# Slot loop of a mixture-of-experts stage: the copy of the transposed rows moved from VectorE to ScalarE

## The chip, the core and the metric

One core of a Trainium2 chip runs the whole program. The metric is the device time of one execution in microseconds, the median of several runs. The engines are TensorE (PE; its weight loads are shown apart as PEld), VectorE (DVE), ScalarE (ACT), GpSimd (POOL) and SyncE (SP), each with its own queue of instructions that it works off in order; semaphores connect them.

## What is computed

The input is 32 sequences of 64 tokens with 128 features, 2048 tokens in all. Two layers follow each other, each of a gated cross-attention and a gated feed-forward part; layer 0 has softmax attention with 16 heads and a mixture of experts, layer 1 a gated cell with exponential decays and a feed-forward part with quantised activations and a convolution. The change lies in the mixture of experts:

```
logits = xf @ Wr
probs = softmax(logits)
topk_p, topk_i = top_k(probs, 2)
gate = topk_p / sum(topk_p), scattered to (tokens, 8)
routed = 0
for e in range(8):
    h = new_gelu(xf @ Wfc[e] + bfc[e]) @ Wproj[e] + bproj[e]
    routed = routed + h * gate[:, e:e+1]
out = shared + routed
```

Each token goes to two of eight experts with 128 -> 512 -> 128 features, all in fp32; a shared expert sees every token.

## The kernel before

The program has three stages, with a barrier of all engines between them: `attention`, `experts` and `cell_and_feed_forward`. Only `experts` is touched.

In `experts` the rows of all chosen token-expert pairs lie in DRAM, sorted by expert into tiles of 128 rows, called slots. After the shared expert is through, a loop works on NS = 39 such tiles. For tile j:

- SyncE loads the tile's rows into `xs` (L1062), far ahead.
- TensorE transposes them (`transpose_slots`, L1179) into PSUM bank j % 2.
- VectorE copies the transposed rows out of PSUM into `xsT`, a ring of three (`slots_transposed`, L1366).
- VectorE copies the weights of the tile's expert, 1156 columns, from `w_all` into `w_now`, also a ring of three (`weights_of`, L1361). The number of the expert is read from memory into a register of VectorE (`expert_of`, L1356).
- TensorE runs the four up matmuls into bank 2 + j % 2 (`up_slots`, L1186).
- ScalarE applies Gelu with a bias, four activations of 128 columns, into `hs` (L1121). The table load for Gelu stands at the head of this loop.
- TensorE runs the four down matmuls into bank 6 + j % 2 (`down_slots`, L1196).
- VectorE adds the bias of the second projection and writes the result over `xs` (`result`, L1372).
- GpSimd scatters the result to its place in DRAM (L1100).

When all 39 scatters have landed, SyncE loads the results back (L1069); the barrier follows, and then the third stage begins by adding the results to the tokens (L2021).

Each fp32 matmul shows as two records in the trace, so four matmuls are x8. The order is written out by hand, engine by engine. TensorE has, in round j: transpose of j+2, up of j+1, down of j. VectorE has in round j: the copy of the transposed rows of j+2, then in four steps the destinations of a group of tiles if j is one of 0, 3, 7, 13, 21, 30 (`destinations`, L1388 to L1391), then one preparation step for the third stage, then the result of j and the weights of j+3. The preparation steps are in rounds 4 to 11 the centred values (L1278), in 12 to 17 the parts of a bias (L1312 to L1322), in 18 a scale, in 19 to 24 the ternary weights (L1297 to L1303), in 25 to 28 the weights by tap (L1419, L1306). Ahead of the loop VectorE makes the weights of tiles 0, 1 and 2 and then copies the transposed rows of tiles 0 and 1.

The waits that matter: the up matmuls of j wait for `xsT` of j, for `w_now` of j and for Gelu of j-2; the copy of the transposed rows of j waits for their transpose and for the up matmuls of j-3; the weights of j wait for the down matmuls and the result of j-3.

Of the kernel before, what the change touches and what calls it, by code (L numbers as in the profile page):

```python
# [23 lines left out]
ACT = mybir.ActivationFunctionType  # L24
# [4 lines left out]
P = 128  # L29
# [15 lines left out]
NS = 2 * T + E - 1  # L45
# [30 lines left out]
def ge(eng, sem, value):  # L76

    if value > 0:
        eng.wait_ge(sem, value)
# [16 lines left out]
def in_turn(eng, sem):  # L96


    count = 0

    def one(instruction):
        nonlocal count
        count += 1
        instruction.then_inc(sem, 1)
        eng.wait_ge(sem, count)
        return count
    return one
# [883 lines left out]
def experts(nc, b):  # L991
# [9 lines left out]
    with ExitStack() as ctx:  # L1001
        def sb(name, shape, dt=F32):
            return ctx.enter_context(nc.sbuf_tensor(name, shape, dt))

        s = Semaphores()
# [6 lines left out]
        bank, X, lg, ident, tg, w_all, gate, rank, earlier = (  # L1012
            b.bank, b.X, b.lg, b.ident, b.tg, b.w_all, b.gate, b.rank, b.earlier)
# [26 lines left out]
        xsT = sb("xsT", [P, 3, P])  # L1040
# [7 lines left out]
        @block.sync  # L1048
        def _(sp):

            sp.wait_ge(s.clear_from, 1)
            for e in range(E):
                row = sp.value_load(clear_i[0:1, e:e + 1], min_val=0, max_val=(E * REGION - 1) * P)
                sp.dma_start(b.slots_x[bass.ds(row, P), :], b.zero_rows[:, :]).then_inc(s.cleared, 16)
            sp.wait_ge(s.tile_no, 2)
            sp.wait_ge(b.rest_cleared, 16)
            sp.wait_ge(s.cleared, 16 * E)
            sp.wait_ge(b.scattered, 16 * 2 * T)
            for i in range(len(x_in)):
                for j in range(CUTS[i], CUTS[i + 1]):  # L1060
                    block_no = sp.value_load(from_i[0:1, j:j + 1], min_val=0, max_val=E * REGION)
                    sp.dma_start(xs[:, j, :], b.slots_x[bass.ds(block_no * P, P), :]).then_inc(x_in[i], 16)  # L1062

            sp.wait_ge(s.y_out, 16 * NS)
            yd = b.tokens_y.rearrange("(t p k) d -> k p t d", p=P, k=2)
            for g in range(4):
                r = slice(4 * g, 4 * g + 4)
                for k, to in enumerate(tokens_results(b)):
                    sp.dma_start(to[:, r, :], yd[k][:, r, :]).then_inc(b.back_in[g], 16)  # L1069
# [33 lines left out]
        @block.scalar  # L1103
        def _(act):
            act.wait_ge(b.bias_done, 1)
            act.wait_ge(b.early_up, EARLY_UP)
            for i in range(NBLK):
                for c in range(NC):
                    ge(act, s.up_mm, NC * i + c + 1 - EARLY_UP)
                    ge(act, s.dn_mm, i - 1)  # L1110
                    act.activation(h[:, i % 2, c, :], bank[4 + c if i == 0 else c][:, :], ACT.Gelu_apprx_tanh,
                                   bias=w_all[:, E, W_B + c:W_B + c + 1]).then_inc(s.gelu, 1)
            act.wait_ge(s.dif, 1)
            act.activation(ex[:, :, :], dif[:, :, :], ACT.Exp).then_inc(s.ex, 1)

            for j in range(NS):
                act.wait_ge(s.s_up, j + 1)
                act.wait_ge(s.w_copy, j + 1)
                ge(act, s.s_dn, j - 1)
                for c in range(NC):  # L1120
                    mm = act.activation(hs[:, j % 2, c, :], bank[2 + j % 2][:, P * c:P * c + P], ACT.Gelu_apprx_tanh,  # L1121
                                        bias=w_now[:, j % 3, W_B + c:W_B + c + 1])
                mm.then_inc(s.s_gelu, 1)

        @block.tensor
        def _(pe):
# [85 lines left out]
        def _(dve):  # L1212
# [62 lines left out]
            def centred_values(i):  # L1275

                r, q = slice(S * (i % 2), S * (i % 2) + S), slice(4 * (i // 2), 4 * (i // 2) + 4)
                dve.tensor_tensor(b.v1[r, q, :, i % 2, 0:DH], b.ctx_tok[r, q, :].rearrange("p t (h d) -> p t h d", h=H1),  # L1278
                                  v_sum[r, q, :].unsqueeze(3).to_broadcast([S, 4, H1, DH]), ALU.subtract)
# [8 lines left out]
            def ternary_scales():  # L1288
                dve.wait_ge(s.total_mm, 1)
                prep(dve.tensor_scalar(b.w_mean[:, :], bank[4][:, 0:2], 1.0 / (D * HID), QMIN, ALU.mult, ALU.max))  # L1290
                prep(dve.reciprocal(b.w_scale[:, :], b.w_mean[:, :]))
# [4 lines left out]
            def rounded(w, tern, scale):  # L1296
                prep(dve.tensor_scalar(tern, w, scale, ROUND, ALU.mult, ALU.add))  # L1297
# [4 lines left out]
            def at_most(tern):  # L1302
                prep(dve.tensor_scalar_min(tern, tern, 1.0))  # L1303
# [5 lines left out]
            def split_bias(part):  # L1309

                if part == 0:
                    prep(dve.tensor_copy(b.b3[0:1, :], b.conv_b_row[:, :]))  # L1312
                if part == 1:
                    prep(dve.tensor_tensor(b.b_rest[:, 0, :], b.conv_b_row[:, :], b.b3[0:1, :], ALU.subtract))
                if part == 2:
                    prep(dve.tensor_copy(b.b3[32:33, :], b.b_rest[:, 0, :]))
                if part == 3:
                    prep(dve.tensor_copy(b.b_rest[:, 1, :], b.b3[32:33, :]))
                if part == 4:
                    prep(dve.tensor_tensor(b.b_rest[:, 1, :], b.b_rest[:, 0, :], b.b_rest[:, 1, :], ALU.subtract))  # L1320
                if part == 5:
                    prep(dve.tensor_copy(b.b3[64:65, :], b.b_rest[:, 1, :]))  # L1322
# [32 lines left out]
            def expert_of(j):  # L1355
                return dve.value_load(tile_i[0:1, j:j + 1], min_val=0, max_val=E - 1)  # L1356
# [3 lines left out]
                ge(dve, s.y, j - 2)  # L1360
                dve.tensor_scalar_mul(w_now[:, j % 3, :], w_all[:, bass.ds(e, 1), :].rearrange("p a n -> p (a n)"), 1.0).then_inc(s.w_copy, 1)  # L1361

            def slots_transposed(j):
                dve.wait_ge(s.xs_mm, j + 1)
                ge(dve, s.s_up, j - 2)
                dve.tensor_copy(xsT[:, j % 3, :], bank[j % 2][:, 0:P]).then_inc(s.xs_copy, 1)  # L1366

            def result(j):
                dve.wait_ge(s.s_dn, j + 1)
                dve.wait_ge(s.w_copy, j + 1)  # L1370
                dve.wait_ge(s.xs_mm, j + 1)
                dve.tensor_tensor(xs[:, j, 0:D], bank[6 + j % 2][:, 0:D], w_now[:, j % 3, W_BP:W_BP + D], ALU.add).then_inc(s.y, 1)  # L1372
# [4 lines left out]
            for j in range(3):  # L1377
                weights_of(j, expert_of(j))
            e = expert_of(3)
            slots_transposed(0)  # L1380
            slots_transposed(1)
            to_step = in_turn(dve, s.to_steps)

            def destinations(g):

                r = slice(CUTS[g], CUTS[g + 1])
                dve.wait_ge(x_in[g], 16 * (r.stop - r.start))
                to_step(dve.tensor_tensor(to_f[:, r], xs[:, r, SECOND], tile_e[:, r], ALU.is_equal))  # L1388
                to_step(dve.tensor_tensor(to_f[:, r], to_f[:, r], xs[:, r, TO], ALU.add))
                to_step(dve.tensor_copy(to_i[:, r], to_f[:, r]))  # L1390
                dve.tensor_tensor(to_i[:, r], to_i[:, r], unused[:, r], ALU.bitwise_or).then_inc(s.to, 1)  # L1391

            for j in range(NS):
                if j + 2 < NS:
                    slots_transposed(j + 2)
                if j in CUTS:
                    destinations(CUTS.index(j))
                if j == 4:
                    dve.wait_ge(s.made, 9)
                if 4 <= j < 12:  # L1400
                    centred_values(j - 4)
                if 12 <= j < 18:
                    split_bias(j - 12)
                if j == 18:
                    ternary_scales()
                if j == 19:
                    rounded(w1, t1, b.w_scale[:, 0:1])
                if j == 20:
                    at_least(t1)
                if j == 21:  # L1410
                    at_most(t1)
                if j == 22:
                    rounded(w2, t2, b.w_scale[:, 1:2])
                if j == 23:
                    at_least(t2)
                if j == 24:
                    at_most(t2)
                if j == 25:
                    prep(dve.tensor_scalar_mul(b.tap_scale[:, :, :], b.conv_w_sb[:, :, :], b.w_mean[:, 0:1]))  # L1419
                if 26 <= j < 26 + TAPS:  # L1420
                    with_tap(j - 26)
                result(j)
                if j + 3 < NS:
                    weights_of(j + 3, e)
                if j + 4 < NS:
                    e = expert_of(j + 4)
# [891 lines left out]
```

## Time and profile before

| | |
|---|---|
| median of 3 runs | 383.02 us (382.94 to 383.24) |
| the profiled execution, its own time | 380.4 us |
| its span, first to last instruction | 378.7 us |
| PE busy, PEld busy | 82%, 60% of the span |
| DVE, ACT, POOL busy | 70%, 50%, 52% |
| mean granted TensorE clock | 0.919 |
| costliest groups of the slot loop | L1186 PE 45.6 us, L1121 ACT 44.6, L1196 PE 41.4, L1361 DVE 29.7, L1372 DVE 11.3, L1366 DVE 11.3 |

Busy time is the union of an engine's instructions; matmuls are pipelined and their ends are modelled, so the starts of weight loads tell more of TensorE's pace than its busy share. A wait is put down to the semaphore that came last. The clock is given as a share of full speed.

### The profile page before, as it was taken

The page shows a single profiled execution, that of the slowest core. Times are in us where ns is not written, and L with a number is a line of the kernel's source. Part 1 is how long each engine was busy: PE and PEld are TensorE (multiplying, and loading weights), DVE is VectorE, ACT ScalarE, POOL GpSimd, SP SyncE. Part 2 cuts the span into 40 slices and gives each one's busy share as a digit, 9 for nine tenths or more (in the row PEclk, how much of TensorE's full clock was granted, in tenths as well). Part 3 has the DMA queues.
Part 4 walks back from the last instruction along what each step waited for, and adds up shares of the span by engine and source line. Part 5 has one row for each costly group of instructions (what it writes and reads, how often), then busy time and mean ns, then how long its engine had stood idle before and what let it go on. Part 6 is the DMA issues. An engine that isn't in the chain of part 4 may idle for free. (4 is left out here: it accounts for less than half of the span.)

```text
span 378.7 us, 8796 instructions
## 1 busy us (share of the span) xinstructions
PE 309.3 (82%) x2906; PEld 225.4 (60%) x2906; DVE 265.4 (70%) x821; ACT 187.8 (50%) x479; POOL 197.4 (52%) x239
## 2 busy tenths in 40 slices
PE   1769999788639969799999999136498999999985
PEld 1547787566326668798888999135266344454342
DVE  4457988989525945588888885077648996866843
ACT  1468888686124420454554655031166466573332
POOL 4596576148857781044454555218989834322400
PEclk9989999999968987699999999855589999999999
DMA  4999200001101312233101000340000000000102
GB/s 118 215 333 269 76 2 3 2 10 38 38 14 56 108 42 61 59 90 86 54 26 35 28 29 31 90 134 0 1 2 0 3 1 2 1 29 2 29 0 57
DMA packets 35319, 20.57 MB, mean 54 GB/s; under 512 B 9490, under 2 KB 32954, under 8 KB 35274
## 3 DMA queue, kind: packets, MB, share of 16 engines
q1 hardware_dynamic: 32570, 15.57, 16.5%
q0 software_dynamic: 2272, 4.24, 3.5%
q8 instruction: 24, 0.39, 0.4%
q10 hardware_dynamic: 432, 0.20, 0.2%
q14 instruction: 21, 0.17, 0.1%
HBM read 14.12 MB, written 6.33 MB: 54 GB/s over the span
## 5 line engine op out<-in xcount | busy, mean ns | idle before, releaser
L1100 POOL DMA_INDIRECT tokens_y<-xs,to_i x39 | 40.2, 1031 | 56.4 <-DVE xs L1372 53.0
L1121 ACT ACTIVATE hs<-bank,w_now 128x128 f32<-128x128 f32 x156 | 44.6, 368 | 39.2 <-PE bank L1186 37.2
L1186 PE MATMUL bank<-xsT,w_now 128*128 128x128 f32 x312 | 45.6, 291 | 6.3 <-DVE xsT L1366 6.1
L1186 PEld LDWEIGHTS bank<-xsT,w_now 128*128 128x128 f32 x312 | 39.5, 198 | 11.1 <-DVE xsT L1366 10.6
L1886 PE MATMUL bank<-f_w1T,f_xs 128*64 128x512 f32 x192 | 44.7, 600 | 0.4 <-ACT f_xs L1668 0.3
L1196 PE MATMUL bank<-w_now,hs 128*128 128x128 f32 x312 | 41.4, 276 | 0.3 <-ACT hs L1121 0.3
L174 POOL DMA_INDIRECT slots_x<-x2n,slot_i x32 | 32.5, 1015 | 14.3 <-issue 8.7
L1196 PEld LDWEIGHTS bank<-w_now,hs 128*128 128x128 f32 x312 | 38.2, 193 | 0.5 <-ACT hs L1121 0.5
L1361 DVE TENSOR_SCALAR w_now<-w_all 128x1156 f32 x39 | 29.7, 763 | 8.4 <-DVE xs L1372 7.7
L1537 POOL TENSOR_SCALAR w_all<-w_all,dim_head 128x512 f32<-128x512 f32 x16 | 25.8, 1627 | 3.2 <-ACT w_all L1629 3.2
L1681 ACT ACTIVATE f_hs<-bank 128x512 f32<-128x512 f32 x16 | 9.6, 598 | 34.1 <-PE bank L1888 31.2
L836 DVE TENSOR_REDUCE smx<-bank 128x8 f32<-128x512 f32 x32 | 21.2, 684 | 6.7 <-PE bank L695 6.5
L1886 PEld LDWEIGHTS bank<-f_w1T,f_xs 128*64 128x64 f32 x192 | 12.9, 136 | 20.1 <-issue 18.8
L529 ACT ACTIVATE pt<-bank 128x512 f32<-128x512 f32 x32 | 18.9, 596 | 10.7 <-PE bank L710 10.5
L710 PE MATMUL bank<-ident,pr 128*128 128x128 f32 x128 | 20.0, 281 | 3.5 <-ACT ctxT L500 2.9
L524 ACT ACTIVATE pr<-pr 128x512 f32<-128x512 f32 x32 | 20.0, 626 | 4.3 <-DVE pr L841 4.3
L841 DVE TENSOR_TENSOR pr<-bank,smx 128x512 f32<-128x512 f32 x32 | 21.3, 683 | 0.5 <-DVE x2n L167 0.2
L1139 PE MATMUL bank<-w_all,h 128*128 128x128 f32 x128 | 16.6, 294 | 3.3 <-DVE X L1338 3.3
L1139 PEld LDWEIGHTS bank<-w_all,h 128*128 128x128 f32 x128 | 16.2, 209 | 4.6 <-issue 4.6
L710 PEld LDWEIGHTS bank<-ident,pr 128*128 128x128 f32 x128 | 14.2, 144 | 5.5 <-issue 3.2
L1131 PE MATMUL bank<-xT,w_all 128*128 128x512 f32 x26 | 14.4, 710 | 3.7 <-PEq L93 3.7
L1544 POOL TENSOR_TENSOR m_scaled<-m_hv,row 128x256 f32<-128x256 f32 x8 | 6.1, 758 | 21.0 <-ACT m_hv L1656 21.0
(304 smaller groups left out, 708.8 us busy)
## 6 DMA issues: line engine op xcount, KB each, us to landing
xs<-slots_x SPq DMA_DIRECT2D x39, 65.0 KB, 1.9
w_all<-in_L_ffn_Wfc SPq DMA_DIRECT2D x8, 256.0 KB, 5.8
w_all<-in_L_ffn_Wproj SPq DMA_DIRECT2D x8, 256.0 KB, 5.5
X<-in_x SPq DMA_DIRECT2D x4, 256.0 KB, 4.4
ctx_tok<-in_ctx SPq DMA_DIRECT2D x4, 256.0 KB, 5.0
xT<-tokens_y SPq DMA_DIRECT2D x4, 256.0 KB, 4.6
x2n<-tokens_y SPq DMA_DIRECT2D x4, 256.0 KB, 5.3
out_x<-X SPq DMA_DIRECT2D x3, 256.0 KB, 2.3
```

The source lines that it names most:

```text
L174: pool.indirect_dma_start(b.slots_x, bass.IndirectOffsetOnAxis(ap=b.slot_i[:, t, k:k + 1], axis=0), b.x2n[:, t, :], None).then_inc(b.scatt ...
L710: mm = pe.transpose(bank[2 + r % 2][:, P * bi:P * bi + P], pr[:, u % 2, r, bi, :], ident[:, :])
L836: dve.tensor_reduce(smx[:, r, :], bank[4 + r][:, :].rearrange("p (i k) -> p i k", k=S), AX_X, ALU.max).then_inc(s.smax, 1)
L841: dve.tensor_tensor(pr[:, u % 2, r, :, :].rearrange("p b (a k) -> p (b a) k", k=S), bank[4 + r][:, :].rearrange("p (i k) -> p i k", k=S), ...
L1100: pool.indirect_dma_start(b.tokens_y, bass.IndirectOffsetOnAxis(ap=to_i[:, j:j + 1], axis=0), xs[:, j, 0:D], None, bounds_check=2 * TOK - ...
L1121: mm = act.activation(hs[:, j % 2, c, :], bank[2 + j % 2][:, P * c:P * c + P], ACT.Gelu_apprx_tanh, bias=w_now[:, j % 3, W_B + c:W_B + c + 1])
L1139: mm = pe.matmul(bank[6 + i % 2][:, D * t:D * t + D], h[:, i % 2, c, P * t:P * t + P], w_all[:, E, W_DN + D * c:W_DN + D * c + D], start=c ...
L1186: mm = pe.matmul(bank[2 + j % 2][:, P * c:P * c + P], w_now[:, j % 3, W_UP + P * c:W_UP + P * c + P], xsT[:, j % 3, :], start=True, stop=True)
L1196: mm = pe.matmul(bank[6 + j % 2][:, 0:D], hs[:, j % 2, c, :], w_now[:, j % 3, W_DN + D * c:W_DN + D * c + D], start=c == 0, stop=c == NC - 1)
L1361: dve.tensor_scalar_mul(w_now[:, j % 3, :], w_all[:, bass.ds(e, 1), :].rearrange("p a n -> p (a n)"), 1.0).then_inc(s.w_copy, 1)
L1537: pool.tensor_scalar_mul(qm[:, h, r], xT[:, r], b.dim_head[:, h:h + 1]).then_inc(s.qm, 1)
L1886: pe.matmul(bank[4 + t % 2][S * b2:S * b2 + S, :], xs[:, 2 * t + b2, tap:tap + S], w1T[:, tap, :], start=tap == 0, stop=False)
```

## The change

`slots_transposed` moves from VectorE's program to ScalarE's. There it is a plain Copy activation of the same 128 x 128 fp32 elements from the same PSUM bank into the same ring, with the same two waits and the same semaphore at its end. ScalarE has the copies of tiles 0 and 1 ahead of the loop, and in round j the copy of j+2 behind the four activations of j. On VectorE the copies are left out and everything else keeps its order.

```diff
@@ ScalarE @@
+            def slots_transposed(j):
+                act.wait_ge(s.xs_mm, j + 1)
+                ge(act, s.s_up, j - 2)
+                act.activation(xsT[:, j % 3, :], bank[j % 2][:, 0:P], ACT.Copy).then_inc(s.xs_copy, 1)
+
+            slots_transposed(0)
+            slots_transposed(1)
             for j in range(NS):
                 act.wait_ge(s.s_up, j + 1)
                 act.wait_ge(s.w_copy, j + 1)
...
                 mm.then_inc(s.s_gelu, 1)
+                if j + 2 < NS:
+                    slots_transposed(j + 2)
@@ VectorE @@
-            def slots_transposed(j):
-                dve.wait_ge(s.xs_mm, j + 1)
-                ge(dve, s.s_up, j - 2)
-                dve.tensor_copy(xsT[:, j % 3, :], bank[j % 2][:, 0:P]).then_inc(s.xs_copy, 1)
...
             for j in range(3):
                 weights_of(j, expert_of(j))
             e = expert_of(3)
-            slots_transposed(0)
-            slots_transposed(1)
...
             for j in range(NS):
-                if j + 2 < NS:
-                    slots_transposed(j + 2)
                 if j in CUTS:
                     destinations(CUTS.index(j))
```

ScalarE, from the end of the shared expert into the slot loop, as the difference of the two orders (line numbers with a plus are those of the changed program; L1114 is an Exp for the gates, L1119 the copy, L1128 Gelu):

```order
 L1114 ACT_TABLE_LOAD
 L1114 ACTIVATE ex<-dif 128x128
-L1121 ACT_TABLE_LOAD
-L1121 ACTIVATE hs<-bank,w_now 128x128 x156
+L1119 ACTIVATE xsT<-bank 128x128 x2
+L1128 ACT_TABLE_LOAD
+L1128 ACTIVATE hs<-bank,w_now 128x128 x4
+L1119 ACTIVATE xsT<-bank 128x128
+L1128 ACTIVATE hs<-bank,w_now 128x128 x4
+L1119 ACTIVATE xsT<-bank 128x128
```

Two copies now stand ahead of the one table load, and then a copy stands behind every four activations.

VectorE before, in rounds 4 and 5 (ISA and TENSOR_LOAD rows are the register work for the expert's number; `v` is the tile of centred values):

```order
L1366 COPY xsT<-bank 128x128
L1278 TENSOR_TENSOR v<-ctx_tok,v_sum 64x16x32
L1372 TENSOR_TENSOR xs<-bank,w_now 128x128
L1361 ISA
L1361 TENSOR_SCALAR w_now<-w_all 128x1156
L1356 TENSOR_LOAD tile_i
L1356 ISA x2
L1366 COPY xsT<-bank 128x128
L1278 TENSOR_TENSOR v<-ctx_tok,v_sum 64x16x32
L1372 TENSOR_TENSOR xs<-bank,w_now 128x128
```

VectorE now, in the same rounds (L1287, L1376, L1370 and L1365 are the former L1278, L1372, L1361 and L1356):

```order
L1287 TENSOR_TENSOR v<-ctx_tok,v_sum 64x16x32
L1376 TENSOR_TENSOR xs<-bank,w_now 128x128
L1370 ISA
L1370 TENSOR_SCALAR w_now<-w_all 128x1156
L1365 TENSOR_LOAD tile_i
L1365 ISA x2
L1287 TENSOR_TENSOR v<-ctx_tok,v_sum 64x16x32
L1376 TENSOR_TENSOR xs<-bank,w_now 128x128
```

The copy is gone from between the weights and the centred values; nothing else has moved.

## Rows read from the trace of the kernel before

**Rows 1.** Timeline, head of the slot loop: start us, us, engine, line, operation, count, idle before.

```profile
149.91 0.67 PE L1179 MATMUL bank<-ident,xs 128*128 128x128 f32 x2
...
151.32 2.26 DVE L1361 TENSOR_SCALAR w_now<-w_all 128x1156 f32 x3 [0.76 <-issue]
152.16 1.28 ACT L1121 ACT_TABLE_LOAD   x1 [16.85 <-DVE w_now L1361]
153.50 0.48 DVE L1366 COPY xsT<-bank 128x128 f32<-128x128 f32 x2
153.83 1.78 PEld L1186 LDWEIGHTS bank<-xsT,w_now 128*128 128x128 f32 x8 [3.66 <-DVE xsT L1366]
...
155.95 1.14 ACT L1121 ACTIVATE hs<-bank,w_now 128x128 f32<-128x128 f32 x4 [2.50 <-PE bank L1186]
```

**Rows 2.** Busy us by stretch: PE, PEld, DVE, ACT, POOL, PEclk, DMA share, GB/s.

```profile
159.54:234.04 74.50, 71.49 (x598) 67.05 (x597) 61.59 (x152) 40.04 (x140) 36.28 (x35) 1.00 0.17 48
```

**Rows 3.** Timeline, TensorE's weight loads in tiles that nothing holds.

```profile
224.28 0.97 PEld L1196 LDWEIGHTS bank<-w_now,hs 128*128 128x128 f32 x8
...
227.18 0.97 PEld L1186 LDWEIGHTS bank<-xsT,w_now 128*128 128x128 f32 x8
228.07 0.97 PEld L1196 LDWEIGHTS bank<-w_now,hs 128*128 128x128 f32 x8
```

**Rows 4.** Waits, weight loads 150-240 us and VectorE 160-234: total us, times, longest.

```profile
PEld bank L1186 <- DVE xsT L1366: 10.6, 20, 3.7
...
DVE xsT L1366 <- issue: 1.0, 3, 0.4
```

**Rows 5.** Timeline, VectorE in two tiles with centred values.

```profile
179.38 0.76 DVE L1361 TENSOR_SCALAR w_now<-w_all 128x1156 f32 x1 [0.21 <-DVE xs L1372]
180.10 0.29 DVE L1366 COPY xsT<-bank 128x128 f32<-128x128 f32 x1
180.31 0.67 DVE L1278 TENSOR_TENSOR v<-ctx_tok,v_sum 64x512 f32<-64x512 f32 x1
...
182.19 0.29 DVE L1366 COPY xsT<-bank 128x128 f32<-128x128 f32 x1
182.51 0.69 DVE L1278 TENSOR_TENSOR v<-ctx_tok,v_sum 64x512 f32<-64x512 f32 x1
...
183.72 0.76 DVE L1361 TENSOR_SCALAR w_now<-w_all 128x1156 f32 x1 [0.21 <-DVE xs L1372]
```

**Rows 6.** Groups by line: shapes, count, then busy us, mean ns, idle before.

```profile
L1366 DVE COPY xsT<-bank 128x128 f32<-128x128 f32 x39 | 11.3, 291 | 3.9 <-PE bank L1179 2.5 <-issue 1.0
```

**Rows 7.** Timeline, VectorE in a tile that nothing holds.

```profile
225.48 0.29 DVE L1372 TENSOR_TENSOR xs<-bank,w_now 128x128 f32<-128x128 f32 x1 [0.29 <-PE bank L1196]
225.99 0.77 DVE L1361 TENSOR_SCALAR w_now<-w_all 128x1156 f32 x1 [0.21 <-DVE xs L1372]
```

**Rows 8.** Timeline, VectorE in round 7, first destination step and what follows the fourth.

```profile
173.00 0.16 DVE L1388 TENSOR_TENSOR to_f<-xs,tile_e 128x6 f32<-128x6 f32 x1
...
173.85 0.69 DVE L1278 TENSOR_TENSOR v<-ctx_tok,v_sum 64x512 f32<-64x512 f32 x1
```

**Rows 9.** Groups by line, 160 to 234 us: the step of round 21.

```profile
L1303 DVE TENSOR_SCALAR tern<-tern 128x512 f32<-128x512 f32 x2 | 0.8, 418 | 0.0
```

**Rows 10.** Timeline, ScalarE in the attention stage: a Copy from PSUM (L559), an Exp.

```profile
24.20 0.28 ACT L559 ACTIVATE wT<-bank 128x128 f32<-128x128 f32 x1
24.36 0.64 ACT L524 ACTIVATE pr<-pr 128x512 f32<-128x512 f32 x1
```

**Rows 11.** Busy us by stretch, the columns of rows 2: the clock as the loop begins.

```profile
156.00:157.00 1.00, 1.00 (x7) 1.00 (x7) 0.73 (x5) 1.00 (x4) 0.00 (x0) 0.50 0.06 17
...
158.00:159.00 1.00, 1.00 (x12) 1.00 (x11) 0.15 (x1) 1.00 (x4) 0.00 (x0) 1.00 0.33 83
```

**Rows 12.** Timeline, behind the loop: first load of results, first step of the cell.

```profile
241.80 0.39 SPq L1069 DMA_DIRECT2D xT<-tokens_y  x1
...
248.91 0.61 DVE L2021 SCALAR_TENSOR_TENSOR X<-xT,gate,X 128x128 f32<-128x128 f32 x2
```

## The prediction

> **What bounds the kernel now.** I read the stretches first, then the waits in the slot loop, then its order of time. The slot loop takes 39 tiles of 128 rows; its first up matmuls load at 153.83 us [rows 1]. The stretch from 159.54 to 234.04 us begins and ends with a load of down matmuls, the second tile's and the 37th's: 35 tiles in 74.50 us, **2.13 us each**, with TensorE's clock granted in full [rows 2]. What could a tile take? Where nothing holds TensorE, the down matmuls of three tiles in a row load at 224.28, in between, and at 228.07 us: 1.895 us a tile [rows 3]. 35 tiles at that pace are 66.3 us, so 8.2 us of the 74.5 is TensorE held back.
>
> Who holds it? The weight loads of the up matmuls wait for VectorE's copy of the transposed rows (xsT), 10.6 us in 20 waits [rows 4]; the longest, 3.66 us, is the loop's first [rows 1]. The copy is late because of where it stands: on VectorE, behind the weights copy of a later tile. Two tiles in a row show it [rows 5]: weights at 179.38, copy at 180.10, centred values at 180.31; then copy at 182.19, centred values at 182.51, and weights again at 183.72. That is 4.34 us for two tiles, 2.17 each. VectorE sets the pace wherever a tile carries one of the preparation steps, and every tile from the fifth to the 29th carries one. ScalarE has room: it is busy 40.04 of the 74.50 us [rows 2].
>
> **What the change does to the loop.** It takes 39 copies of 291 ns off VectorE and puts 39 on ScalarE [rows 6].
>
> *Off VectorE.* From a copy's start to the next start are 0.21 and 0.32 us in the two tiles above. Without them they take 3.81 us, 1.905 a tile, against TensorE's 1.895. A tile without a preparation step takes VectorE 0.51 us from result to weights (225.48 to 225.99) [rows 7] and 0.72 from weights to the next start (179.38 to 180.10) [rows 5], 1.23 us, which leaves 0.66 us a tile for other work.
>
> *What is late next:* the weights copy (w_now). It still follows the result, and the result still follows the down matmuls. In the free stretch the down matmuls loaded from 224.28 lead to the result at 225.48 and to weights that end at 226.76 [rows 7], and the up matmuls that read these load from 227.18 [rows 3]: VectorE may be 0.42 us late before TensorE notices. Centred values of 0.69 us just keep level, as the 1.905 shows. A tile in which four small destination steps are added carries more, 0.85 us at the eighth (173.00 to 173.85) [rows 8]; I take 0.8 for the others. Eighth tile: 0.85 + 0.69 - 0.66 - 0.42 = 0.46 us of stall. Fourteenth, with a step of like size and some 0.37 us of that lateness still there: 0.8 + 0.69 - 0.66 + 0.37 - 0.42 = 0.78. Twenty-second, with a step of 0.42 [rows 9]: 0.8 + 0.42 - 0.66 - 0.42 = 0.14. Some 0.1 more in the tiles behind the eighth. Sum 1.5 us; the destinations of the fourth and 31st tiles (0.8 against 0.66 + 0.42) fit. **Loop: 66.3 + 1.5 = 67.8 us, 6.7 less than 74.5.**
>
> One allowance: three times VectorE started a copy late for nothing that the profile shows, 1.0 us in all [rows 4]. Most such gaps will fall into cover now; I leave 0.3 us of them on the path.
>
> *On ScalarE.* Nothing in the trace shows a copy between Gelus. The nearest row is a plain copy of the same shape out of PSUM, 0.28 us at 24.20; the far bound is the Exp behind it, 0.64 us for four times the columns [rows 10]. I take 0.28 and keep 0.64. Four Gelus take 1.14 us [rows 1], so a tile takes ScalarE 1.42 us (at most 1.78), under 1.895 either way. What queues behind the new wait? Copy j+2 stands behind Gelu j, and Gelu j+1 behind the copy. Gelu j starts as the up matmuls of j end; the transpose of j+2 is through before it is done, and the copy ends some 1.5 us after those up matmuls. Gelu j+1 can't start before 1.895 us after them, so it isn't held, and the up matmuls of j+2 come two tiles (3.79 us) after those of j. The loop through both engines, up matmuls to Gelus to copy to the up matmuls of j+2, is even with the 2.12 us that the first up matmuls took at half the clock (153.83 to 155.95) [rows 1] only 2.12 + 1.14 + 0.34 = 3.6 us per two tiles, 1.8 a tile. So the copies cost nothing, under cover of TensorE's 1.895 us a tile; bare they would cost 0.28 each, 11 us.
>
> The Trainium skill, "ScalarE: Activation LUTs", section Rules for kernel authors, speaks against the move: plain elementwise work belongs on VectorE, which it puts at up to about three times the rate in bf16. By an estimate from that figure (three times 291 ns) ScalarE would need 2.01 us a tile and the time would be near 377; the 0.28 us in the row does not agree for this fp32 shape.
>
> **What it does at the loop's start.** The first two transposes are through on TensorE by 150.58 us, but VectorE copies them only at 153.50, behind three weights copies that it begins at 151.32 [rows 1]. On ScalarE nothing stands ahead: before the table load at 152.16 it idled 16.85 us. So xsT is there at about 150.9, and the first up matmuls then wait for the first weights: 151.32 + 0.76 (duration from [rows 5]) = 152.08. They load near 152.13 and not at 153.83, **1.7 us earlier**. The table load for Gelu waits for these weights, as it did, and ends at 153.44; the first Gelu needs it near 154.25 (2.12 us behind the first load, as before). The granted clock is 0.50 (1.2 GHz) there and 1.00 (2.4 GHz) from 158 us on [rows 11]; I let that rise move with the matmuls and count nothing for it.
>
> **Behind the loop** nothing absorbs it: the results are loaded back from 241.80 on and the cell's first work starts at 248.91, each behind the step before it [rows 12]. The loop's gain passes on whole.
>
> **Sum** for the profiled execution: 6.7 + 1.7 - 0.3 = 8.1 us, span 378.7 to 370.6, own time 380.4 to 372.3. The runs shown have a median of 383.02, 2.6 above that execution; the same 8.1 off the median is **374.9**. The far end is all of the loop's 8.2 and 1.7 at the start: 9.9, 373.1.
>
> **Rivals.**
> *VectorE stays the bound* (0.10). The 0.11 us by which the start after a copy came later in every second tile (0.32 against 0.21) may not belong to the copy and may stay. Thirteen tiles carry a step of about 0.69 us (eight centred values, two bias steps, three tap products), and there it would come out bare, some 0.12 each, with 0.11 at each of three destinations: 1.9 us, gain 6.2, 376.8 us. For: it is there in the rows. Against: without the copy there is one start less to be late.
> *The start gains nothing* (0.08): the first up matmuls are held by something that the copy hid. 8.1 - 1.7 = 6.4, 376.6 us. Against: the weights are the only other thing that they read. Both together (0.02): 378.5.
> *TensorE is the bound already* (0.04): its weight loads are busy 67.05 of 74.50 us, 90%, VectorE 61.59, 83% [rows 2]; relief for VectorE would then give nothing, 383.0. Against: the gaps have an owner, and tiles without preparation already run at 1.895.
> The Trainium skill makes a rule of that, "Perfetto Trace Analysis", section Identifying the Most-Contended Engine: optimize first the engine with the highest occupancy, judged on TensorE by its weight loads. The trace agrees that TensorE comes first, and shows it unfilled.
> *A table load at every change between Copy and Gelu* (0.02), the slower case: two loads of 1.28 us a tile on ScalarE [rows 1], 1.14 + 0.28 + 2.56 = 3.98 us against 2.13, 39 x 1.85 = 72 us more, 455. It decides once copy and loads pass 0.99 us a tile. Against: the order of the changed program has one load in the loop, behind the first two copies, and a Copy and an Exp stood side by side without one [rows 10].
>
> **How the numbers follow.** The forecast has 0.74, with 373.1 to 376.2 as its own range. The range reaches to the two rivals at 376.6 and 376.8: 373.1 to 377.0, which leaves out 0.08. A measurement here tells 0.2%, 0.8 us, from no change. All cases but two are faster by more: 0.94; no change 0.04; slower 0.02.
>
> **What would show it.** Right: next to no waits of the up matmuls for xsT, down matmuls 1.89 us apart nearly everywhere, waits for w_now of 0.1 to 0.8 us around the eighth, 14th and 22nd tiles, first up matmuls near 152.1, ScalarE's copies near 0.28 us, the cell's first work near 240.8. Wrong: waits for w_now in most tiles from the fifth to the 29th (first rival), first up matmuls still past 153.5 (second), more table loads than one in the loop (last).

## The result, and the profile after

| | before | changed |
|---|---|---|
| runs beside each other, median | 382.98 us (381.17 to 383.24, 4 runs) | **372.08 us** (371.3 to 373.75, 4 runs) |
| ratio, 95% interval | | **0.9731** [0.9687, 0.9776] |
| the profiled execution, its own time and span | 380.4, 378.7 | 372.22, 370.5 |

The kernel became 10.3 us faster by the ratio, 8.6 to 12.0. Ratios, here and below, leave out executions more than 1.5% above the fastest of their kernel (one each in e3 and e5, two in e8), which the medians count. The two profiled executions lie 8.2 apart. The forecast of 374.9 missed the median by 2.8 us, and the median lies below the range's low end of 373.1.

Head of the loop in the timeline of after, against [rows 1] (L1119 is the copy, L1195 the up matmuls, L1205 the down matmuls, L1370 the weights copy):

```profile
150.24 0.49 ACT L1119 ACTIVATE xsT<-bank 128x128 f32<-128x128 f32 x2 [15.08 <-PE bank L1188]
151.16 2.26 DVE L1370 TENSOR_SCALAR w_now<-w_all 128x1156 f32 x3 [0.76 <-issue]
...
152.04 1.78 PEld L1195 LDWEIGHTS bank<-xsT,w_now 128*128 128x128 f32 x8 [2.02 <-issue]
152.07 2.05 PE L1195 MATMUL bank<-xsT,w_now 128*128 128x128 f32 x8 [1.65 <-DVE w_now L1370]
...
158.52 0.64 PEld L1205 LDWEIGHTS bank<-w_now,hs 128*128 128x128 f32 x5
```

The copies are done at 150.73 us, 1.2 before the first weights (151.16 + 0.76); now those are what the matmuls wait for. The up matmuls load 1.79 us earlier than before (0.16 of it because VectorE's first weights copy itself began at 151.16 and not at 151.32), but the second down matmuls only 1.02 (158.52 against 159.54). The stretches say why, in the columns of [rows 2]; first before, then after:

```profile
157.00:158.00 1.00, 1.00 (x7) 1.00 (x7) 0.12 (x1) 0.22 (x2) 0.00 (x0) 0.56 0.35 67
```

```profile
157.00:158.00 1.00, 1.00 (x8) 1.00 (x8) 0.22 (x1) 0.28 (x2) 0.00 (x0) 0.65 0.20 52
...
158.52:226.36 67.84, 67.25 (x598) 66.49 (x597) 52.40 (x117) 45.77 (x175) 36.65 (x35) 1.00 0.19 53
```

The granted clock goes from 0.50 (1.2 GHz) to 1.00 (2.4 GHz) in the same microsecond as before [rows 11], although the matmuls began 1.8 us earlier. More of them ran at half the clock. By an estimate from these rows the clock rose near 157.88 us before and 157.70 after; from the first load of up matmuls to the second of down matmuls that is 4.05 us at half the clock and 1.66 at the full one before, 5.66 and 0.82 after, the same work either way (3.68 and 3.65 us at the full clock). Why the rise did not come earlier stays open, and e2 below shows an execution in which it did.

The last row is the loop, second to 37th down matmuls: 67.84 us for 74.50 [rows 2]. VectorE carries 52.40 us for 61.59, ScalarE 45.77 for 40.04. Weight loads in it that had to wait, from the timeline:

```profile
173.26 0.97 PEld L1195 LDWEIGHTS bank<-xsT,w_now 128*128 128x128 f32 x8 [0.44 <-issue]
...
185.46 0.97 PEld L1195 LDWEIGHTS bank<-xsT,w_now 128*128 128x128 f32 x8 [0.56 <-issue]
...
200.82 0.97 PEld L1195 LDWEIGHTS bank<-xsT,w_now 128*128 128x128 f32 x8 [0.17 <-issue]
```

All three follow the end of a weights copy on VectorE by 0.07 us, as its timeline shows (172.43 + 0.76 = 173.19, 184.63 + 0.76 = 185.39, and for the third 199.99 + 0.76 = 200.75):

```profile
172.43 0.76 DVE L1370 TENSOR_SCALAR w_now<-w_all 128x1156 f32 x1 [0.21 <-DVE xs L1376]
...
184.63 0.76 DVE L1370 TENSOR_SCALAR w_now<-w_all 128x1156 f32 x1 [0.21 <-DVE xs L1376]
```

The copies by line, and the waits of the up matmuls' weight loads from 150 to 232 us:

```profile
L1119 ACT ACTIVATE xsT<-bank x39: 277/294/297, 150.2 to 225.8; 128x128 f32<-128x128 f32 x39
```

```profile
PEld bank L1195 <- issue: 3.2, 4, 2.0
```

The 20 waits for xsT [rows 4] are gone: one wait of 2.0 us at the loop's head (the matmul row above names the weights), and three in the loop. Behind the loop, against [rows 12]:

```profile
234.00 0.39 SPq L1069 DMA_DIRECT2D xT<-tokens_y  x1
...
240.66 0.61 DVE L2021 SCALAR_TENSOR_TENSOR X<-xT,gate,X 128x128 f32<-128x128 f32 x2
```

So the 8.25 us by which the cell begins earlier are 1.02 at the start, 6.66 in the loop and 0.57 between the 37th down matmuls and the cell's first work.

### The profile page after: what moved, and what is told of

The parts are those of the page before. It is cut to its first block and busy times, and to the rows that moved or that the text cites. A ratio compares the mean times of both kernels' runs of the same rounds, so it can differ in the third digit from the quotient of the medians.

```text
span 370.5 us, 8796 instructions
## 1 busy us (share of the span) xinstructions
PE 306.4 (83%) x2906; PEld 226.0 (61%) x2906; DVE 254.8 (69%) x782; ACT 194.3 (52%) x518; POOL 197.5 (53%) x239
## 5 line engine op out<-in xcount | busy, mean ns | idle before, releaser
L1128 ACT ACTIVATE hs<-bank,w_now 128x128 f32<-128x128 f32 x156 | 44.5, 368 | 24.8 <-PE bank L1195 24.8
L1195 PE MATMUL bank<-xsT,w_now 128*128 128x128 f32 x312 | 43.4, 284 | 2.2 <-DVE w_now L1370 1.6
L1205 PE MATMUL bank<-w_now,hs 128*128 128x128 f32 x312 | 42.2, 279 | 0.3 <-ACT hs L1128 0.3
L1195 PEld LDWEIGHTS bank<-xsT,w_now 128*128 128x128 f32 x312 | 39.6, 199 | 3.4 <-issue 3.2
L1205 PEld LDWEIGHTS bank<-w_now,hs 128*128 128x128 f32 x312 | 38.8, 196 | 0.5 <-ACT hs L1128 0.5
L1370 DVE TENSOR_SCALAR w_now<-w_all 128x1156 f32 x39 | 30.0, 770 | 8.5 <-DVE xs L1376 7.7
L1376 DVE TENSOR_TENSOR xs<-bank,w_now 128x128 f32<-128x128 f32 x39 | 11.3, 291 | 14.1 <-PE bank L1205 13.7
L1119 ACT ACTIVATE xsT<-bank 128x128 f32<-128x128 f32 x39 | 11.4, 293 | 15.8 <-PE bank L1188 15.8
```

Source lines behind the costliest of these rows:

```text
L1195: mm = pe.matmul(bank[2 + j % 2][:, P * c:P * c + P], w_now[:, j % 3, W_UP + P * c:W_UP + P * c + P], xsT[:, j % 3, :], start=True, stop=True)
L1205: mm = pe.matmul(bank[6 + j % 2][:, 0:D], hs[:, j % 2, c, :], w_now[:, j % 3, W_DN + D * c:W_DN + D * c + D], start=c == 0, stop=c == NC - 1)
```

## The experiments

"Loop" is again the time from the second down matmuls to the 37th in the profiled execution, "start" the load of the first up matmuls. Each timed kernel was compared with the kernel before on the same chip, in five rounds.

**The two kernels again.** e1 is the kernel before and e2 the changed one, both unedited.

> The kernel before, unchanged, for a second profile of it. Theory A (the sum of the profiled execution holds; the median of before lies 2.6 us above its profiled execution because some stage outside the slot loop was slower in the other executions): time 381 to 383, and in its profile the 35 tiles between the second and the 37th down matmuls take 74.5 us within 0.5, any excess lies elsewhere. Theory B (the slot loop of before itself varies from execution to execution, since VectorE sets its pace and starts late now and then): the 35 tiles take 75.5 to 77 us in an execution of 382 to 383.

Measured: 381.56 us (379.64 to 382.69), ratio 1.0004 [0.9978, 1.0029]; loop 74.64, start 153.79. The profiled execution took 380.12 us, so it can't decide about the long executions that theory B speaks of; e9 can.

> The changed kernel, unchanged, for a narrower interval and a second profile. Theory A: 8 to 8.5 us below before if both are sampled often enough, 35 tiles in 67.8 us within 0.5. Theory B: 9.5 to 11 us below before, 35 tiles in 67.8 us within 0.5 again, since TensorE sets the pace now.

Measured: 373.68 us (371.74 to 375.84), ratio 0.9807 [0.9771, 0.9844], 7.4 us faster; loop 67.70, start 152.14. The loop repeats within 0.14 us, the time doesn't: 8.6 to 12.0 us gained in the first comparison, 6.0 to 8.7 in this. The gain lies below both theories, with A's 8 to 8.5 inside the interval. At the start this execution did better than the first: its second down matmuls load at 158.04, 5.90 us behind the first load of up matmuls, where after takes 6.48 and four executions of the kernel before 5.70 to 5.82. Here the clock rose about 1.1 us earlier than in after:

```profile
156.00:157.00 1.00, 1.00 (x8) 1.00 (x8) 0.00 (x0) 0.83 (x4) 0.00 (x0) 0.70 0.24 61
```

It had also fallen later: it was granted at 1.00 from 148 to 149 us, while TensorE's matmuls ahead of the loop ended, and at 0.50 in after. e3, e11 and e12 have the late rise of after (6.47 to 6.59 us).

**The two parts apart.** e3 puts only the copies of tiles 0 and 1 on ScalarE:

```diff
@@ ScalarE, with the changed kernel's slots_transposed @@
+            slots_transposed(0)
+            slots_transposed(1)
@@ VectorE, in slots_transposed @@
+                if j == 2:
+                    dve.wait_ge(s.xs_copy, 2)
@@ VectorE, ahead of the loop @@
-            slots_transposed(0)
-            slots_transposed(1)
```

> Only the copies of tiles 0 and 1 go to ScalarE, the other 37 stay on VectorE. By the prediction's terms: first up matmuls near 152.1 us, 1.7 us less than before, the tile's pace unchanged at 2.13 us. Rival (the start gains nothing of its own, the loop is held by VectorE anyway): within 0.5 us of before.

Measured: 379.96 us, ratio 0.9961 [0.993, 0.9991], 0.3 to 2.7 us faster; start 152.42, second down matmuls 159.01 (0.53 earlier than in the kernel before), loop 74.68. e4 is the other part: 37 copies on ScalarE, those of tiles 0 and 1 on VectorE behind its three weights copies.

```diff
@@ against the changed kernel, ScalarE @@
+                if j == 2:
+                    act.wait_ge(s.xs_copy, 2)
...
-            slots_transposed(0)
-            slots_transposed(1)
@@ VectorE, ahead of the loop @@
+            for j in range(2):
+                dve.wait_ge(s.xs_mm, j + 1)
+                dve.tensor_copy(xsT[:, j % 3, :], bank[j % 2][:, 0:P]).then_inc(s.xs_copy, 1)
```

> Copies 0 and 1 stay on VectorE behind the three weights copies, the other 37 go to ScalarE. By the prediction's terms: 6.4 to 6.7 us less than before, first up matmuls near 153.8 us, 35 tiles in 67.8 us. If the gain is 10 us because of the loop (theory B): 8 to 9 us less than before.

Measured: 374.74 us, ratio 0.9833 [0.9803, 0.9862], 6.4 us faster; start 153.71, loop 67.82. The parts add up, and the loop is nearly all of it. The up matmuls start 1.4 us earlier in e3, of which part is lost to the late rise of the clock, as in after.

**Is it the copy's load on VectorE, or its place?** e5 keeps all copies on VectorE and moves each to between the result of j and the weights of j+3.

```diff
@@ against the kernel before @@
             slots_transposed(1)
+            slots_transposed(2)
...
-                if j + 2 < NS:
-                    slots_transposed(j + 2)
...
                 result(j)
                 if j + 3 < NS:
+                    slots_transposed(j + 3)
                     weights_of(j + 3, e)
```

> The kernel before with all copies still on VectorE, but the copy of tile j+3 put between the result of j and the weights of j+3. Theory place: VectorE idles 0.21 us between a result and the weights, waiting for its own semaphore, and a copy of 0.29 us put there costs next to nothing; then the 35 tiles take 68.3 us within 0.7 and the time falls by 5.5 to 6.5 us, nearly the change's gain in the loop without ScalarE. Theory load: VectorE's work per tile decides wherever it stands; then the 35 tiles stay at 73 to 75 us and the time within 1.5 us of before.

Measured: 375.08 us, ratio 0.9809 [0.9767, 0.9852]; loop **68.55**. VectorE carries all 39 copies, and the loop is still 5.95 us shorter, of the 6.66: place, then, not load. The time fell by 7.3 us (5.7 to 8.9), which can't be told from the changed kernel's gain. (The profiled execution took 378.98 us, the longest of the six; it was late already at its start, 157.66, ahead of the loop.) VectorE in its loop, from the timeline:

```profile
180.87 0.29 DVE L1372 TENSOR_TENSOR xs<-bank,w_now 128x128 f32<-128x128 f32 x1
181.08 0.28 DVE L1366 COPY xsT<-bank 128x128 f32<-128x128 f32 x1
181.38 0.76 DVE L1361 TENSOR_SCALAR w_now<-w_all 128x1156 f32 x1
```

From result to weights are 0.51 us, as without a copy between them (225.48 to 225.99 [rows 7]). The 0.21 us that VectorE idled between result and weights take the copy in. e8 is the test from the other side: the changed kernel, with an idle copy left on VectorE in the old place.

```diff
+        spare = sb("spare", [P, P])
...
             for j in range(NS):
+                if j + 2 < NS:
+                    dve.tensor_copy(spare[:, :], bank[5][:, 0:P])
```

> The changed kernel with a copy of the same shape out of an idle PSUM bank left on VectorE, at the place where the transposed rows were copied, that nobody waits for. It gives VectorE its old load back without the old wait. Theory (VectorE's time per tile decides, and the weights are late next): 35 tiles in 72.5 to 74.5 us, waits for w_now in place of those for xsT, time 4.5 to 6.5 us above the changed kernel. Rival (what counted was that the up matmuls waited for the copy itself): 67.8 us, as the changed kernel.

Measured: 378.77 us, ratio 0.989 [0.9856, 0.9924]; loop 72.29, 0.2 below the expected 72.5 to 74.5: 4.45 of the 6.66 us come back, and of the time 4.2 us (2.9 to 5.5) stay gained. So a copy in the old place costs most of the gain, although nobody waits for it; a loop of 67.8 us, the rival's, is refuted. Ten loads of up matmuls wait from 160 to 236 us, and each follows the end of a weights copy by 0.07 or 0.08 us, as expected. The profile puts three of them down to ScalarE's copy, the longest among them, but that copy had ended at 177.30:

```profile
177.03 0.76 DVE L1371 TENSOR_SCALAR w_now<-w_all 128x1156 f32 x1 [0.21 <-PE bank L1206]
...
177.86 0.97 PEld L1196 LDWEIGHTS bank<-xsT,w_now 128*128 128x128 f32 x8 [1.14 <-ACT xsT L1120]
```

Where the other 2.2 us went was not tried apart.

**Does ScalarE's cover hold?** e6 doubles its copy.

```diff
+        spare = sb("spare", [P, 4, P])
...
                 ge(act, s.s_up, j - 2)
+                act.activation(spare[:, j % 4, :], bank[j % 2][:, 0:P], ACT.Copy)
                 act.activation(xsT[:, j % 3, :], bank[j % 2][:, 0:P], ACT.Copy).then_inc(s.xs_copy, 1)
```

> The changed kernel with each of ScalarE's 39 copies preceded by a second copy of the same rows into a spare tile. It doubles the cost that the prediction put at nothing (0.28 us a tile, 1.7 us of ScalarE's work in a tile of 1.895). Theory: 35 tiles still 67.8 us within 0.3, time within 0.8 us of the changed kernel. Rival (ScalarE is close to setting the pace): 0.1 to 0.28 us more a tile, 4 to 10 us.

Measured: 375.13 us, ratio 0.9825 [0.9791, 0.9859]; loop 67.86. One tile of ScalarE in its loop:

```profile
194.89 0.30 ACT L1120 ACTIVATE spare<-bank 128x128 f32<-128x128 f32 x1
195.05 0.30 ACT L1121 ACTIVATE xsT<-bank 128x128 f32<-128x128 f32 x1
195.77 0.37 ACT L1130 ACTIVATE hs<-bank,w_now 128x128 f32<-128x128 f32 x1 [0.42 <-PE bank L1197]
```

Even with two copies ScalarE idles 0.42 us in each 1.90, waiting for TensorE. The loop held, the time did not: 6.7 us are gained (5.4 to 8.0) where within 0.8 of the changed kernel's gain was expected, which was 10.3, 7.4 and, in e11, 8.05. These gains differ among themselves by up to 2.9, so the time decides nothing here.

**Are the stalls that are left the destination rounds'?** e7 lets the preparation steps skip those rounds and come later (the step's number then counts its own rounds instead of j).

```diff
+            step = 4
             for j in range(NS):
...
-                if j == 4:
+                if j not in CUTS and j >= 4:
+                    i = step
+                    step += 1
+                else:
+                    i = -1
+                if i == 4:
...
-                if 4 <= j < 12:
-                    centred_values(j - 4)
+                if 4 <= i < 12:
+                    centred_values(i - 4)
...
```

> The changed kernel with the preparation steps moved on by a round wherever a destination group falls into the same round. By the prediction's terms the 1.5 us of stalls behind tiles 8, 14 and 22 go: 35 tiles in 66.3 us within 0.3, time 1.4 us below the changed kernel. Rival (the loads of the up matmuls are held there by something else): 67.8 us, as the changed kernel.

Measured: 374.56 us, ratio 0.9787 [0.9744, 0.983]; loop 66.85, where 66.3 +- 0.3 was expected. 1.0 of the 1.5 us of stalls went; one wait of 0.31 us stays, at 186.20. It is the shortest loop of all, but the whole time can't be told from the changed kernel's.

**Where executions of one program differ.** Three more profiles, and the changed kernel in five rounds once more.

> The kernel before, profiled once more. Theory (executions of one program differ ahead of the loop): the 2nd to the 37th down matmuls take 74.5 to 74.8 us whatever this execution's own time is; if its own time is t, its first up matmuls start at about 153.8 + (t - 380.4), within 0.5 us. Rival (the spread lies in the loop or behind it): the loop or the stretch from the cell's first work to the end carries what t has over 380.4.

> The same once more, for another execution. Theory: loop 74.5 to 74.8 us, the first up matmuls at about 153.8 + (t - 380.4). Rival: the excess of t over 380.4 lies in the loop or behind it.

> The changed kernel a third time, in five rounds. Theory: its loop is 67.7 to 67.9 us; the times spread over some 371.3 to 376, and their median lies 7 to 9 us below that of the kernel before beside it. Rival (the change is worth the 10.9 us that the first three runs of before and the first four of after have between them): 10.5 to 11.5 us below it.

> The changed kernel once more. Theory: loop 67.7 to 67.9 us; if its own time is t, its first up matmuls start at about 152.0 + (t - 372.2), within 1 us. Rival: the excess of t over 372.2 lies in the loop or behind it.

| profiled execution | own time | first Exp | attention's last activation | start | loop | cell's first work |
|---|---|---|---|---|---|---|
| before | 380.4 | 19.44 | 98.73 | 153.83 | 74.50 | 248.91 |
| e10, before | 380.38 | 19.57 | 98.88 | 154.05 | 74.49 | 248.91 |
| e9, before | 382.44 | 20.93 | 101.29 | 156.34 | 74.48 | 251.00 |
| after | 372.22 | 19.44 | 98.67 | 152.04 | 67.84 | 240.66 |
| e11, after | 372.06 | 19.50 | 98.75 | 152.16 | 67.84 | 240.70 |
| e12, after | 373.19 | 19.46 | 98.74 | 152.09 | 67.84 | 240.09 |

For the kernel before the theory holds, at the edge of its range and on one long execution: e9's loop takes what it took and starts 2.51 us later, where 2.04 +- 0.5 was expected. What it has over 380.4 was lost in the attention stage, 1.49 us by the first Exp, 2.56 by the last activation. For e12 it fell, though the start lies inside the wide range of 1 us: its loop starts as in after, and its cell begins 0.57 us earlier; what it has over 372.22 lies behind the loop, in the cell, where the clock fell to 0.50 from 282 to 286 us and in after didn't.

In five rounds e11 had 372.97 us (371.18 to 375.37), ratio 0.9789 [0.9743, 0.9834], 8.05 us faster (6.3 to 9.8). Over all comparisons the kernel before has 54 runs from 379.52 to 383.76, median 381.6, and the changed one 16 from 371.18 to 375.84, median 372.8.

## Why the prediction missed, step by step

- *The step that failed* is the last: "The runs shown have a median of 383.02, 2.6 above that execution; the same 8.1 off the median is 374.9". The three runs of 382.94 to 383.24 were no level of the kernel; 54 runs have a median 1.4 us lower, and executions of the same program lie up to 4.2 us apart, within one comparison too. Off that median the same sum gives 373.5, off the profiled execution 372.3, and the changed kernel's own profiled execution took 372.22. That base is 1.4 of the 2.8 us missed. Another 0.7 is that the first four runs of the changed kernel lie that far below the median of its 16, and 0.7 remains: the medians of all runs lie 8.8 us apart and not 8.1, and where this lies is not shown. The range added up the unknowns of the sum and had no term for how executions differ; the "0.2%, 0.8 us" that a measurement was to tell was 1.7 us either way in the first comparison.
- *The loop* was forecast at 67.8 us and took 67.84 (67.70 to 67.86 in e2, e4, e6, e11 and e12). 30 of 35 tiles are within 0.03 us of the 1.895 of the free stretch [rows 3]. The stalls came where they were put: 0.46 forecast behind the eighth tile, 0.47 between the down matmuls' loads (and 0.24 in the two tiles after it, forecast 0.1); 0.78 behind the 14th, 0.59 measured; 0.14 behind the 22nd, 0.20 measured. In all 1.5 and 1.5, with some luck, as the misses behind the eighth and the 14th nearly cancel.
- *ScalarE's copy* was taken at 0.28 us between 0.28 and 0.64 and took 0.294. It costs the loop nothing, and e6 shows that twice as much doesn't either. The Trainium skill, "ScalarE: Activation LUTs", section Rules for kernel authors, sends plain elementwise work (relu, max, min, add, mul) to VectorE, up to about three times as fast in bf16. For this fp32 copy out of PSUM the rows give both engines the same duration, 294 ns and 291 [rows 6].
- *The start* was forecast 1.7 us earlier and was 1.79, but "I let that rise move with the matmuls and count nothing for it" was wrong in the execution of after: the rise came only some 0.2 us earlier, and 0.77 us of the gain went. In e2 the rise did move and nearly nothing was lost, so the 0.77 us is no fixed price of the change.
- *The allowance* of 0.3 us was not needed; the stretch behind the loop, said to pass the gain on whole, gave 0.57 more. The loads behind the loop differ by as much in executions of one program (from the first load to the cell's first work 6.75 to 7.11 us in four of before, 5.94 to 6.81 in four of after), so I don't credit the change with it. That the sum of 8.1 met the 8.2 of the two profiled executions is thus partly two errors against each other: -0.7 at the start, +0.9 here.
- *Why the copy was late* was told rightly as its place, but not in full: the prediction took the move off VectorE for what frees it. e5 frees nearly as much loop time (68.55) by putting the copy into a gap of VectorE's own.
- *The rivals.* VectorE as the bound would have shown waits in most tiles from the fifth to the 29th: there are three in the loop. TensorE as the bound already (PEld 90% busy) is refuted by the 6.66 us; in the changed loop PEld is busy 66.49 of 67.84, 98%. That the start gains nothing is refuted by the 1.79 us, and by e3. One table load stands in the loop (1.28 us at 152.00), not two a tile.

## What to carry to other kernels

Before moving an operation to another engine, look for a place on its own engine where that engine idles between two of its own operations: there an operation that depends on neither neighbour can cost nothing. Price a change against the execution whose trace it was read from, and give the range a term for how far executions of the unchanged program lie apart, since a median of three can sit at one edge. Where work is moved ahead of a rise of the clock, price it at the clock that the stretch had.

## What the runs showed of the hardware

*A gap on an engine can take in an operation.* VectorE idles 0.21 us between result and weights ([0.21 <-DVE xs L1372] in [rows 7]); in e5 an independent copy of 0.28 us fits there at no cost. The wait for the result alone doesn't make the gap: each of the destination steps waits for the step before it too, and starts 0.03 to 0.04 us behind its end, here in the kernel before:

```profile
222.86 0.16 DVE L1388 TENSOR_TENSOR to_f<-xs,tile_e 128x9 f32<-128x9 f32 x1
223.05 0.17 DVE L1389 TENSOR_TENSOR to_f<-to_f,xs 128x9 f32<-128x9 f32 x1
```

The Trainium skill, "VectorE: DVE Perf Modes", section The DRAIN you can't avoid, reports eight copies in a row that took the same time with a semaphore after each as with one at the end. These rows fit that better than a wait of 0.21 us would. Ahead of the weights, behind the wait, stands also the register work for the expert's number (the ISA row in VectorE's order); that it makes up the rest of the gap was not tried apart.

*Executions differ by TensorE's pace outside the changed stage.* In e9 the clock was granted at 0.50 from 76 to 78 us, where the kernel before's own profile has 1.00; in e12 from 282 to 286. And from 16 to 20 us the records grant 1.00 to both while the same 32 matmuls take 1.17 us in one execution and 2.09 in the other; first before, then e9, from the timelines of TensorE:

```profile
16.75 1.17 PE L695 MATMUL bank<-k,q 32*128 32x128 f32 x32
```

```profile
17.32 2.09 PE L695 MATMUL bank<-k,q 32*128 32x128 f32 x32
```

Their weight loads take 0.98 and 1.79 us, a ratio of 1.83, as between the two levels of the clock in the slot loop (0.97 us for eight loads at 1.00 [rows 3], 1.78 at 0.50 [rows 1]). The Trainium skill, "TensorE: Matmul & The Clock Gate", section Seeing it yourself, warns that records of the clock gate have been seen to be unreliable on trn2, and these rows agree: the durations, not the granted clock, show the half rate. What decides it from one execution to the next stays open.
